# Second-layer edge sums: ScalarE too moves rows one by one, for one tile of every 128

## The diff under test

Tiles are now side tiles by their number over 32. If that is even and at least 2, SyncE moves the rows as before (24 tiles). If it is 5, 9, 13 and so on to 45, ScalarE moves them (11 tiles), five rows a turn, in 26 turns of every 32. GpSimd passes over both kinds. There are eight side buffers in place of two. The slot table, the numbering in the ring and the waits for side rows follow. The diff:

```diff
--- before.py
+++ after.py
@@ -27,7 +27,10 @@
 RING = 32
 LANDING = RING // U + 2
 SIDE = 64
-SIDES = 2
+STRIDE = SIDE // 2
+SIDES = 8
+PART = 5
+PARTS = -(-P // PART)
 AHEAD = SIDE // U + 1
 SIDE_ROWS = P * U // SIDE
 TG = -(-T // U)
@@ -39,6 +42,7 @@
 TERM_GROUPS = TERM_RING // U
 PAIR_RING = TERM_RING // 2
 PICKS = 2
+SIDE_STREAMS = ((0, SIDE), (STRIDE, 4 * STRIDE))
 HOTS = 2
 FLIP_LAG = 1
 PIECES = 8
@@ -222,12 +226,13 @@
 
 def is_side(tile):
 
-    return tile > 0 and tile % SIDE == 0
+    return tile % STRIDE == 0 and tile // STRIDE not in (0, 1, 3) and (tile // STRIDE) % 4 != 3
 
 
 def place_in_ring(tile):
 
-    return tile - (max(tile, 1) - 1) // SIDE
+    before = tile - (max(tile, 1) - 1) // SIDE - (max(tile, STRIDE + 1) - STRIDE - 1) // (4 * STRIDE)
+    return before
 
 
 def ring_tile(place):
@@ -1738,6 +1743,7 @@
         rows = sb("t_rows", [P, (RING + SIDES) * XW])
         slots, needs = sb("t_slots", [P, S // 4], i32), sb("t_needs", [P, S // 16], i32)
         on_side, side_slot = sb("t_on_side", [P, S // 4], i32), sb("t_side_slot", [P, S // 4], i32)
+        passed = sb("t_passed", [P, S // 4], i32)
         side_in = [sem(f"t_side_in{u}") for u in range(SIDES)]
         ends_at, ends_diag, ends = sb("t_ends_at", [P, C]), sb("t_ends_diag", [P, C, P // U]), sb("t_ends", [1, C * P // U], i32)
         att = [sb(f"t_att{u}", [P, U, P]) for u in range(ATT_RING)]
@@ -1754,6 +1760,24 @@
         slots_set, needs_set, ends_spread, ends_summed, ends_set = (sem(f"t_{n}") for n in ("slots_set", "needs_set", "ends_spread", "ends_summed", "ends_set"))
         block = ctx.enter_context(nc.Block())
 
+        def load_side_rows(eng, tile, first, count):
+            q, at, u = tile % P, tile // P * P + first, tile // STRIDE % SIDES
+            nodes = nc.values_load_multi_w_load_instructions(
+                t["ids1"].rearrange("q c e -> q (c e)")[q:q + 1, at:at + count], engines=[eng.engine], min_val=0, max_val=N - 1,
+                skip_runtime_bounds_check_because="every row number of an edge is that of a node")[1]
+            for n, node in enumerate(nodes):
+                column = (RING + u) * XW
+                eng.dma_start(rows[first + n:first + n + 1, column:column + XW], t["xj_rows"][bass.ds(node, 1), :])\
+                    .then_inc(side_in[u], 16)
+
+        def load_between(eng, g, rest):
+            turn = g + 4 * STRIDE // U + 4 - rest * STRIDE // U
+            tile, part = turn // STRIDE * 4 * STRIDE + rest * STRIDE, turn % STRIDE
+            if part < PARTS and is_side(tile) and tile < T:
+                if part == 0:
+                    eng.wait_ge(summed, (g - 2) * U)
+                load_side_rows(eng, tile, part * PART, min(PART, P - part * PART))
+
         @block.sync
         def _(sp):
             for n, (lo, hi) in enumerate(halves):
@@ -1761,21 +1785,10 @@
                 sp.dma_start(t["a1_rows"][lo * P:hi * P, :].rearrange("(c p) e -> p c e", p=P), a1_steps[:, lo:hi, :]).then_inc(a1_stored, 16)
             sp.wait_ge(a1_stored, 2 * 16)
             sp.wait_ge(ends_set, 1)
-            def load_side_rows(m, first, count):
-                tile = m * SIDE
-                q, at = tile % P, tile // P * P + first
-                nodes = nc.values_load_multi_w_load_instructions(
-                    t["ids1"].rearrange("q c e -> q (c e)")[q:q + 1, at:at + count], engines=[sp.engine], min_val=0, max_val=N - 1,
-                    skip_runtime_bounds_check_because="every row number of an edge is that of a node")[1]
-                for n, node in enumerate(nodes):
-                    column = (RING + m % SIDES) * XW
-                    sp.dma_start(rows[first + n:first + n + 1, column:column + XW], t["xj_rows"][bass.ds(node, 1), :])\
-                        .then_inc(side_in[m % SIDES], 16)
-
             def load_side_part(turn):
-                m, part = turn // (SIDE // U), turn % (SIDE // U)
-                if m * SIDE < T:
-                    load_side_rows(m, part * SIDE_ROWS, SIDE_ROWS)
+                tile, part = turn // (SIDE // U) * SIDE, turn % (SIDE // U)
+                if tile < T:
+                    load_side_rows(sp, tile, part * SIDE_ROWS, SIDE_ROWS)
 
             for turn in range(SIDE // U, AHEAD):
                 load_side_part(turn)
@@ -1785,8 +1798,8 @@
                 landings[u] += sum(not is_side(tile) for tile in range(j * U, (j + 1) * U))
                 sp.wait_ge(rows_in[u], 16 * landings[u])
                 if is_side(j * U):
-                    m = j * U // SIDE
-                    sp.wait_ge(side_in[m % SIDES], 16 * P * ((m + 1) // SIDES))
+                    uses = sum(is_side(tile) for tile in range(j * U, 0, -STRIDE * SIDES))
+                    sp.wait_ge(side_in[j * U // STRIDE % SIDES], 16 * P * uses)
                 sp.sem_inc(landed, 1)
                 if 0 <= j - 4 < TG - RING // U + 1:
                     end = sp.value_load(ends[0:1, j - 4:j - 3], min_val=U, max_val=S)
@@ -1832,6 +1845,7 @@
             for g in range(G):
                 if g + LEAD < G:
                     load_a1(g + LEAD)
+                load_between(act, g, 1)
                 at = g % QUARTER
                 need = act.value_load(needs[g // QUARTER * 32:g // QUARTER * 32 + 1, at:at + 1], min_val=1, max_val=TG)
                 a2 = [rows[:, bass.ds(slot * XW + D, 1)] for slot in slots_of(nc, act, slots, g, RING + SIDES)]
@@ -1850,14 +1864,20 @@
             step(dve.tensor_tensor(slots[:, :], t["step_id"][:, :], t["places1"][:, :], ALU.subtract))
             step(dve.tensor_scalar(needs[:, :], slots[:, U - 1::U], 2, None, ALU.logical_shift_right))
             dve.tensor_scalar(needs[:, :], needs[:, :], TG - 1, 1, ALU.min, ALU.add).then_inc(needs_set, 1)
-            step(dve.tensor_scalar(on_side[:, :], slots[:, :], SIDE - 1, None, ALU.bitwise_and))
+            step(dve.tensor_scalar(on_side[:, :], slots[:, :], STRIDE - 1, None, ALU.bitwise_and))
             step(dve.tensor_scalar(on_side[:, :], on_side[:, :], 0, None, ALU.is_equal))
-            step(dve.tensor_scalar(side_slot[:, :], slots[:, :], 1, None, ALU.min))
+            step(dve.tensor_scalar(side_slot[:, :], slots[:, :], SIDE, None, ALU.is_ge))
             step(dve.tensor_tensor(on_side[:, :], on_side[:, :], side_slot[:, :], ALU.mult))
-            step(dve.tensor_scalar(side_slot[:, :], slots[:, :], 1, 1, ALU.max, ALU.subtract))
-            step(dve.tensor_scalar(side_slot[:, :], side_slot[:, :], SIDE.bit_length() - 1, None, ALU.logical_shift_right))
-            step(dve.tensor_tensor(side_slot[:, :], slots[:, :], side_slot[:, :], ALU.subtract))
-            step(dve.tensor_scalar(slots[:, :], slots[:, :], SIDE.bit_length() - 1, None, ALU.logical_shift_right))
+            step(dve.tensor_scalar(side_slot[:, :], slots[:, :], 4 * STRIDE - 1, None, ALU.bitwise_and))
+            step(dve.tensor_scalar(side_slot[:, :], side_slot[:, :], 3 * STRIDE, None, ALU.is_equal))
+            step(dve.tensor_scalar(side_slot[:, :], side_slot[:, :], -1, 1, ALU.mult, ALU.add))
+            step(dve.tensor_tensor(on_side[:, :], on_side[:, :], side_slot[:, :], ALU.mult))
+            step(dve.tensor_copy(side_slot[:, :], slots[:, :]))
+            for first, every in SIDE_STREAMS:
+                step(dve.tensor_scalar(passed[:, :], slots[:, :], first + 1, first + 1, ALU.max, ALU.subtract))
+                step(dve.tensor_scalar(passed[:, :], passed[:, :], every.bit_length() - 1, None, ALU.logical_shift_right))
+                step(dve.tensor_tensor(side_slot[:, :], side_slot[:, :], passed[:, :], ALU.subtract))
+            step(dve.tensor_scalar(slots[:, :], slots[:, :], STRIDE.bit_length() - 1, None, ALU.logical_shift_right))
             step(dve.tensor_scalar(slots[:, :], slots[:, :], SIDES - 1, None, ALU.bitwise_and))
             step(dve.tensor_scalar(slots[:, :], slots[:, :], RING, None, ALU.add))
             step(dve.tensor_scalar(side_slot[:, :], side_slot[:, :], RING - 1, None, ALU.bitwise_and))
```

## The program it belongs to

```python
x0_i = leaky(x0 @ W1 + b1)
x0_j = leaky(x0 @ W2 + b2)
a1 = x0_i @ wa1 + ba1[0]
a2 = x0_j @ wa2 + ba2[0]
row, col = (edge_index[0], edge_index[1])
att = jax.nn.sigmoid(a1[row] + a2[col])
msg = att[:, None] * x0_j[col]
out = jax.ops.segment_sum(msg, row, num_segments=n)
return out + x0
```

## Where the time went without the edit

| | |
|---|---|
| time, median of 3 runs | 5803.2 us (5799.89 to 5812.27) |
| the profiled execution's own time, and its span | 5813.65 us, 5811.8 us |
| mean granted TensorE clock, as a share of full speed | 0.836 |
| busy over the span: TensorE | 4425.3 us (76%) |
| VectorE | 4293.9 us (74%) |
| GpSimd | 4017.3 us (69%) |
| ScalarE | 2282.5 us (39%) |
| the gathers of the second-layer sums, line 1809 | 1540, from 3775.0 us on, the last begins at 5714.5 us |

### One profiled run, no edit

The page is one execution under the profiler, slowest core; times in us unless marked ns, Lnnn a source line. Parts: engine busy times, 40 slices in busy tenths (PEclk is TensorE's granted clock), DMA queues, the critical chain, the costliest instruction groups (busy, mean ns, idle before and its releaser), DMA issues. The chain is left out here.

```text
span 5811.8 us, 88032 instructions
## 1 busy us (share of the span) xinstructions
PE 4425.3 (76%) x15988; PEld 2959.0 (51%) x15988; DVE 4293.9 (74%) x10211; ACT 2282.5 (39%) x5091; POOL 4017.3 (69%) x3910
## 2 busy tenths in 40 slices
PE   9978878788888778379999989956666666666662
PEld 5655555555555555268888744433433334333331
DVE  7969999999999988856666689945555555555557
ACT  2233443433334343156666557622222222222223
POOL 0047777777777777389999745577777777777772
PEclk9978887888878888689999989977777777877786
DMA  7769999999999999158888633366556556565564
GB/s 242 237 204 318 315 314 318 315 303 319 306 312 311 318 329 327 57 173 271 269 271 269 201 91 102 87 175 166 164 165 165 163 164 166 165 165 165 164 165 140
DMA packets 617349, 1288.64 MB, mean 222 GB/s; under 512 B 98023, under 2 KB 200660, under 8 KB 616490
## 3 DMA queue, kind: packets, MB, share of 16 engines
q0 software_dynamic: 199136, 621.61, 36.4%
q1 hardware_dynamic: 346505, 544.01, 27.9%
q10 hardware_dynamic: 71170, 117.38, 6.6%
HBM read 991.68 MB, written 290.95 MB: 221 GB/s over the span
## 5 line engine op out<-in xcount | busy, mean ns | idle before, releaser
L1809 POOL DMA_INDIRECT t_rows<-xj_rows,other x1540 | 1471.4, 955 | 485.5 <-issue 463.3
L1924 PE MATMUL ps_xsum<-t_rows,t_att 128*128 x3328 | 1238.7, 526 | 701.3 <-DVE t_att L1877 701.1
L1924 PEld LDWEIGHTS ps_xsum<-t_rows,t_att 128*128 128x128 f32 x3328 | 750.3, 252 | 1190.8 <-issue 886.1
L1877 DVE SCALAR_TENSOR_TENSOR t_att<-iota,local,t_att 128x128 f32<-128x128 f32 x1664 | 575.5, 346 | 916.2 <-ACT t_att L1843 911.6
L1064 PE MATMUL ps_q<-node_tab,hot 128*128 x3328 | 1082.5, 482 | 1.0 <-DVE s_prod L1035 0.6
L1843 ACT ACTIVATE t_att<-t_att,t_rows 128x128 f32<-128x128 f32 x1664 | 531.2, 389 | 1398.0 <-SPq L1790 1386.4
L925 POOL DMA_INDIRECT s_rows<-kv_rows,other x782 | 744.3, 952 | 262.0 <-issue 221.1
L925 POOL DMA_INDIRECT s_rows<-vk_rows,other x782 | 747.9, 956 | 238.7 <-issue 238.7
L1064 PEld LDWEIGHTS ps_q<-node_tab,hot 128*128 128x128 f32 x3328 | 747.0, 235 | 281.0 <-DVE s_prod L1035 102.8
L1350 POOL TENSOR_TENSOR a_terms<-a_terms,score 128x1040 f32<-128x1040 f32 x391 | 741.7, 1928 | 42.7 <-DMA a_terms<-v_edges 41.1
L947 ACT ACTIVATE apart<-ps_ids,minus_p 128x768 uint8<-128x768 f32 x416 | 374.5, 900 | 953.0 <-PE ps_ids L1048 952.9
(11 more groups left out here) (299 smaller groups left out, 4984.9 us busy)
## 6 DMA issues: line engine op xcount, KB each, us to landing
v_edges<-s_rows SPq DMA_DIRECT2D x782, 260.0 KB, 4.3
a_terms<-v_edges SPq DMA_DIRECT2D x391, 520.0 KB, 4.6
t_att<-a_rows ACTq DMA_DIRECT2D x416, 256.0 KB, 3.4
t_rows<-xj_rows SPq DMA_DIRECT2D x3072, 1.0 KB
kv_rows<-kv_out SPq DMA_DIRECT2D x97, 260.0 KB, 2.1
vk_rows<-kv_out SPq DMA_DIRECT2D x194, 130.0 KB, 2.2
t_rows<-xj_rows,other POOLq DMA_INDIRECT x1540
n_v<-kv_rows SPq DMA_DIRECT2D x97, 130.0 KB, 2.7
```

What stands on the lines that cost most here:

```text
L1809: pool.indirect_dma_start(out=rows[:, at:at + XW], out_offset=None, in_=t["xj_rows"], in_offset=bass.IndirectOffsetOnAxis(ap=t["other1"][: ...
L1877: dve.scalar_tensor_tensor(w, t["iota"][:, :], t["local1"][:, g * U + k:g * U + k + 1], w, ALU.is_equal, ALU.mult)\
L1924: nc.tensor.matmul(ps_sum[g % 4][:, k, :], att[g % ATT_RING][:, k, :], xj[k], start=True, stop=True)\
```

## Timing with the edit

Run time went up by 1.2%.

The kernel with the change took 5880.4 us (median of 4 runs, 5875.0 to 5883.2) against 5807.7 us for the kernel before (4 runs, 5799.9 to 5813.7). The ratio is 1.0121, with a 95% interval from 1.0107 to 1.0135: slower by some 70 us, where 13 us less were forecast. The profiled execution has a span of 5879.1 us, 67.2 us over that of before.

What follows compares the result with a forecast made beforehand. The prediction took GpSimd's gathers for the second-layer sums as the bound: -13.8 us for 11 gathers fewer and +0.6 us for slower gathers give -13.2 us, from 5803.2 to 5790.0 us, range 5783 to 5803.

Steps and rivals of the forecast that it cites:

- GpSimd bounds the stage: Second-layer sums: GpSimd's 1540 gathers, one tile an instruction at 1.258 us, set the pace; VectorE, TensorE and ScalarE wait for rows.
- Eleven gathers fewer save 13.8 us: GpSimd: the 11 gathers taken away lie on the path that sets the end, 11 x 1.258 = 13.8 us saved.
- 0.6 us for slower gathers: GpSimd: gathers slow down beside the new traffic, charged at 0.6 us in all.
- Five rows cost ScalarE 2.0 us: ScalarE's turn: five row issues take about 2.0 us, estimated from SyncE's 0.39 us a row, in 26 of 32 turns.
- Some tenths for the loads of row numbers: ScalarE's turn: loads of five row numbers add some tenths of a us to the 2.0 us, and both fit.
- ScalarE idles 3.66 us of a turn of 4.93 us, so it fits: ScalarE's turn: 3.66 us of 4.93 us are idle, waiting for rows, room enough for the row issues and loads.
- The slot table's eight instructions cost nothing: VectorE's slot table: eight more instructions, about 4 us, delay the first consumer while GpSimd fills 32 free buffers; nothing charged.
- The added wait on the sums is one that is made already: ScalarE's turn: the added wait on the sums is the one a1's load already makes in the same turn.
- The way to the other side that was named: ScalarE: at 0.80 us a row, five exceed its idle time by 0.34 us in 286 turns, adding 97 us; slower's chance 0.12.

## Review

### Why the prediction was wrong

**The main cause: ScalarE's sequencer became the bound of the stage.** In a turn in which it moved five rows, ScalarE needed 5.43 us in the mean, while the kernel before went on at 4.65 us a turn. In 26 of every 32 turns it fell behind by 0.78 us, 20 us in all, and the six others, at about 2.5 us each, gave only 6 x 2.1, some 13 us, of that back: some 7 us lost for each of the 11 tiles. Weights came late, and TensorE was done late with the ring's buffers. SyncE, which hands them on and has no free time in its turn, waited 76.4 us for that, and GpSimd, which had never waited long for a buffer, stood still for 81.8 us beyond its usual gaps. With the change's five row DMAs kept but their row numbers not loaded (one node's row moved in place of all), the kernel took 5799.4 us; with the loads kept and one DMA for the five rows, 5802.3 us; with four rows a turn in all 32 turns, and so every row of the change, 5802.0 us; the change itself 5880.4 us, the kernel before 5809.3 us beside those runs. Neither the loads nor the DMAs exceed the turn. Their sum does.

**Step by step:**

- *"GpSimd bounds the stage."* Right, but by a hair. SyncE, which moves eight rows a turn, had a turn of 4.94 us in the mean, with next to no free time in it (0.9 us of waits from 3800 to 5680 us). One such turn: 0.46 us for a load of where a buffer comes free, 0.69 us for eight row numbers (about 0.53 in every other tile), 3.12 us for the rows, the rest register work. 391 turns of 4.94 us are some 1933 us, an estimate, against 1939.4 us for the gathers. The profile counts an issuing engine as idle, so no busy share tells of this; in the timeline its rows appear every turn without a wait between.
- *"Eleven gathers fewer save 13.8 us."* Mis-sized. With ScalarE's tiles moved by one DMA each (of wrong rows), the gathers' stretch shrank by 6.6 us, to 1932.9 us, about what SyncE's turns need, and the ratio was 0.9982. With SyncE relieved in the same way, it shrank by 17.9 us, some 4 us of it because a gather took 953 ns in place of 955, ratio 0.9974. The full saving was there only once SyncE, too, had time.
- *"0.6 us for slower gathers."* Small as charged: a gather took 956.3 ns in the change, 955.5 before, some 1.3 us over all.
- *"Five rows cost ScalarE 2.0 us."* Right: 2.05 us in the timeline, 2.18 us with the register work around them.
- *"Some tenths for the loads of row numbers", which with the 2.0 us were to fit into ScalarE's idle time.* This is the step that failed, by this cost and by the idle time of the next point. One load of five numbers took 1.14 us (median), 0.57 us when it began at a multiple of 16 bytes. SyncE's load of eight numbers, in the trace of before, takes 0.53 or 0.69 us by tile and was there to be read. The Trainium skill, in "DMA: Bandwidth & Descriptors", section "Latency and other measured facts", gives a floor of about 600 ns for such a load. The traces have medians of 288 ns for one number and 319 ns for four aligned ones, under that floor, and near twice 600 ns for five that are not aligned. The measurement decides.
- *"ScalarE idles 3.66 us of a turn of 4.93 us, so it fits."* Wrong by what idle means. The view gives the engine's idle time, named after what ended it last. In the first part of it the sequencer still loaded `t_needs` and `t_slots` and worked on registers; it was free for 3.24 us. The new work took 3.37 us, from the start of the load of numbers to the start of the next load, and 0.28 us more as that load, of `t_needs`, took 0.57 us after the rows in place of 0.29: 3.65 us. And 4.93 us is a turn that waits until SyncE has counted four new tiles; the mean over all turns is 4.65 us, which leaves 2.96 us free. So such a turn lacks 0.69 us, near the 0.78 us by which the turns with rows exceeded 4.65 us in the mean.
- *"The slot table's eight instructions cost nothing."* Right for GpSimd, which had free buffers meanwhile; SyncE was left out. It begins its rows only after a later table of VectorE's: 15.8 us after the first gather in place of 11.9. From its first row to its last it took 1896.7 us in the kernel before and 1896.0 us with ScalarE's tiles moved by one DMA each, so it also ended later, and these 3.9 us may be about half of the 7 us by which the saving fell short there. That is worked out from the traces; no run took the longer table away.
- *"The added wait on the sums is one that is made already."* Borne out: in the code both wait for the same count, and with four rows a turn, where that wait is the same, TensorE ended 1.8 us of ScalarE's idle time in all.
- *The way to the other side that was named* was ScalarE's turn, at a price of 0.80 us a row, with 5887 us. Its mechanism and nearly its time were what happened, but not by that price: the rows cost what was estimated, and the load and the hidden register work did the rest. That the time came so near is luck. The odds of 0.12 were too low for a step whose slack nobody had measured at the sequencer.

The Trainium skill, in "DMA: Bandwidth & Descriptors", section "Issuing engines are not separate DMA queues", says that issuing on several engines saves only the sequencer's time, "usually small relative to the DMA itself". For rows of 1 KB it is large beside the turn in this trace: 0.39 us a row at SyncE, eight of which fill 3.12 us of its 4.94 us turn; no number here sets it against the DMA itself.

With SyncE's tiles moved by one DMA each and ScalarE's rows as in the change, the kernel took 5857.4 us, so most of the loss doesn't need SyncE's full turn. ScalarE's rows lengthened the gathers' stretch by 76.0 us where SyncE moves rows and by 63.6 us where it doesn't. The traces show the difference behind ScalarE's last rows: up to there 79 and 78 us were lost, and then 4 us were made up beside a full SyncE, 16 us beside a relieved one.

What stays open: how much the lower TensorE clock (0.71 against 0.77 of full speed from 3800 to 5500 us) added was not separated. Nor was it separated which part of the cure with four rows a turn is the shorter load and which the row less in a turn, as that run changed both.

### What to carry to other kernels

Before giving an engine more to issue, list its sequencer's records over one turn (register loads, register work, DMA issues) and take the free time there, not from the engine's idle share. Then set the sum against the mean turn, for the turns in which it all falls together, and look whether a second engine sits right behind the bound, since it caps the saving. Look also at where loads of row numbers start: the ones that began at a multiple of 16 bytes were the short ones here. Four rows in each of 32 turns, all of whose loads begin so, cost nothing here, where five in 26 turns cost 70 us.

### What the runs showed of the hardware that was not expected

- A sequencer's load of numbers from SBUF went by alignment: four in 319 ns (median) when the load began at a multiple of 16 bytes; five in 570 ns so and 1140 ns otherwise; the last three of a tile, not aligned, in about 710 ns. This would fit some 215 ns for each further number, and in a load that begins aligned for each further group of up to four, which is worked out from these durations and not shown by itself. The start decides: a load of five that began one number before a multiple of 16 bytes took about 1130 ns like the other unaligned ones.
- After the row DMAs of a turn, ScalarE's next load took 570 ns (median) in place of 288 ns. It took as long with the row numbers not loaded (about 576 ns), and 487 ns after one DMA of five rows, so it goes with the DMAs. The first row DMA of a turn took about 473 ns in place of 234 ns, with the row numbers loaded or not. What makes them slower is not known.
- From the same turn of ScalarE's loop on, the 210th of 416, each load of row numbers took 0.18 us more (about 1320 ns in place of 1135, 750 in place of 570 and, for four, 500 in place of 315), in the change, with SyncE relieved, with one DMA for the five rows and with four rows a turn. So it goes with the place in the work and not with the time. In the code the turn before is the first to read `t_needs` and `t_slots` from partition 64, while ScalarE's row numbers lie in partition 32. SyncE's loads of eight numbers took about 530 ns for tiles whose numbers lie in partition 0, and 690 ns in partition 64, with its other load from partition 0. A cost of changing between far partitions would fit both; no run tests it.
